# Attention on TensorE in rounds of two score units, with the transposes four units behind

**Profiler page.** How to read it: one execution, slowest core, us unless ns; L and a number is a source line. 1 busy time by engine, 2 the same in 40 slices (tenths; PEclk the granted TensorE clock), 3 DMA queues, 4 the chain that set the end, 5 groups by cost and what they waited for, 6 DMA issues and landing times. The chain is left out here.

```text
span 2831.7 us, 42197 instructions
## 1 busy us (share of the span) xinstructions
PE 2777.1 (98%) x14906; PEld 2206.2 (78%) x14906; DVE 1630.2 (58%) x2447; ACT 1392.1 (49%) x2624; POOL 535.7 (19%) x642
## 2 busy tenths in 40 slices
PE   7999999999999999999999999999999999999998
PEld 6777777777776888888888888888877777777775
DVE  4866866866757443434344434444766666666666
ACT  4866866866867343434343343434434334334331
POOL 2211211211211030302021111203121321321300
PEclk9999999999999999999999999999999999999999
DMA  5323323333334310101010101031100010010001
GB/s 173 85 76 99 97 76 83 104 85 83 92 86 153 111 53 0 52 0 52 0 52 0 52 0 52 15 132 61 49 34 16 30 45 16 30 45 16 30 30 45
DMA packets 51778, 163.48 MB, mean 58 GB/s; under 512 B 8608, under 2 KB 8608, under 8 KB 41888
## 3 DMA queue, kind: packets, MB, share of 16 engines
q1 hardware_dynamic: 51616, 161.26, 18.5%
HBM read 85.73 MB, written 25.17 MB: 39 GB/s over the span
## 5 line engine op out<-in xcount | busy, mean ns | idle before, releaser
L716 PE MATMUL bank<-h,up 128*128 128x512 f32 x6144 | 1434.1, 391 | 10.1 <-issue 10.1
L716 PEld LDWEIGHTS bank<-h,up 128*128 128x128 f32 x6144 | 1149.8, 188 | 253.8 <-issue 14.4
L421 ACT ACTIVATE P<-bank,negmax 128x512 f32<-128x512 f32 x512 | 352.7, 691 | 108.3 <-DVE negmax L410 102.3
L410 DVE TENSOR_REDUCE negmax<-bank 128x1 f32<-128x512 f32 x512 | 341.0, 681 | 83.3 <-PE bank L405 83.3
L733 ACT ACTIVATE act<-bank 128x512 f32<-128x512 f32 x256 | 152.7, 597 | 480.3 <-PE bank L716 342.3
L742 PE MATMUL bank<-hidden,dn 128*128 128x512 f32 x1536 | 367.9, 389 | 0.0
L772 DVE TENSOR_TENSOR prod<-bank,act 128x512 f32<-128x512 f32 x128 | 88.5, 692 | 472.9 <-PE bank L716 472.9
L742 PEld LDWEIGHTS bank<-hidden,dn 128*128 128x128 f32 x1536 | 288.1, 188 | 60.3 <-issue 0.4
L428 PE MATMUL bank<-ident,P 128*128 128x128 f32 x2048 | 309.7, 274 | 10.7 <-ACT ss L293 5.7
L428 PEld LDWEIGHTS bank<-ident,P 128*128 128x128 f32 x2048 | 249.7, 141 | 80.8 <-issue 14.1
L944 ACT ACTIVATE act<-hid 128x512 f32<-128x512 f32 x128 | 80.9, 632 | 365.6 <-DVE hid L969 365.6
(11 more groups left out here) (107 smaller groups left out, 2775.1 us busy)
## 6 DMA issues: line engine op xcount, KB each, us to landing
QK<-stage SPq DMA_DIRECT2D x384, 128.0 KB, 2.4
xn<-x SPq DMA_DIRECT2D x24, 1024.0 KB, 4.9
xr<-x SPq DMA_DIRECT2D x24, 1024.0 KB, 4.8
x<-xr SPq DMA_DIRECT2D x16, 1024.0 KB, 3.9
rawB<-wB SPq DMA_DIRECT2D x16, 768.0 KB, 5.9
rawC<-wC SPq DMA_DIRECT2D x16, 512.0 KB, 3.4
out<-xr SPq DMA_DIRECT2D x7, 1024.0 KB, 4.3
rawD<-wD SPq DMA_DIRECT2D x8, 512.0 KB, 5.8
```

What stands on the lines that cost most here:

```text
L410: dve.reduce_max(negmax[:, n:n + 1], bank[S_BANK[n % 3]][:, :], AX.X, negate=True).then_inc(s_nm, 1)
L421: act_.activation(P[:, n % 4], bank[S_BANK[n % 3]][:, :], ACT.Exp, bias=negmax[:, n:n + 1], accum_out=sums[:, n // UN % 2, c:c + 1]).then_ ...
L716: mm = pe.matmul(bank[to][:, :], up[:, p, a, D * half + 128 * kt:D * half + 128 * kt + 128], h[:, par, c, kt], start=(k == 0), stop=(k == 11))
```

**Old kernel.**

| | before |
|---|---|
| median of 3 runs | 2833.4 us (2832.78 to 2834.79) |
| profiled execution, its own time | 2833.47 us |
| span of its profile | 2831.7 us |
| TensorE busy | 2777.1 us (98%) |
| VectorE busy | 1630.2 us (58%) |
| ScalarE busy | 1392.1 us (49%) |
| transposes of P (L428), 2048 | 309.7 us busy, 274 ns each |
| projections of Q and K (L350), 720 | 249.6 us busy, 431 ns each |
| scores (L405), 512 | 217.1 us busy, 425 ns each |

**Computes.**

```python
def _attention(x, W_q, W_k, W_v, W_o):
    b, l, dm = x.shape
    d_head = dm // N_HEADS
    scale = sqrt(N_HEADS / dm)
...
    attn = jax.nn.softmax(scale * jnp.einsum('bnqd,bnkd->bnqk', q, k), axis=-1)
    o = jnp.einsum('bnqk,bnkd->bnqd', attn, v)
    o = o.transpose(0, 2, 1, 3).reshape(b, l, dm)
    return o @ W_o.T
...
x = x + a_alpha * _attention(_ada_rmsnorm(x, t, attn_gamma_w, attn_beta_w), W_q, W_k, W_v, W_o)
x = x + f_alpha * _swiglu(_ada_rmsnorm(x, t, ffn_gamma_w, ffn_beta_w), gate_w, hidden_w, out_w, out_b)
# then the second layer: RMS norm, up projection, val * gelu(gate), quantized down projection
```

**Patch.** TensorE goes through the units two at a time: two scores, then the transposes of units n - 4 and n - 3 (eight), then four projection matmuls in three of four rounds, and the 32 matmuls with V in the fourth. The number of each kind of matmul stays the same. The lag of the transposes is 4 in place of 3, and that of the multiplication by V 12 in place of 11; the norm's two uses of a transpose bank come one unit later, ahead of the round's scores. The sums' transposes move from the third unit of a group to the fourth. ScalarE exponentiates unit n before it copies the transposes of n - 4, where it copied first; the V projection between the last transposes comes in two parts of six matmuls in place of three of four.

```diff
-LAG = 3
+LAG = 4
 VLAG = LAG + 8
 N_SLOT = LAG + 2
 ROWS_SLOT = LAG + 8
...
-VALUE_PARTS = ((0, 0), (0, 0), (0, 0), (0, 0), (0, 4), (0, 0), (0, 0), (0, 0))
-PROJECT = (2, 2, 2, 2, 0, 2, 2, 0)
+VALUES_AT = 4
+PROJECT = (4, 0, 4, 0, 0, 0, 4, 0)
...
         def pe_A(pe, b, last):
-            for n in range(NU):
+            for n in range(0, NU, 2):
                 g, u = n // UN, n % UN
-                if n >= 3:
-                    scores(pe, b, n)
-                if n == N_SLOT + 1:
-                    pe.wait_ge(s_rc, 4 * (b + 1) + 1)
-                if n == ROWS_SLOT + 1:
-                    pe.wait_ge(s_nr, b + 2)
-                if n >= LAG:
-                    transpose(pe, b, n - LAG)
-                if u == 3 and g > 0:
-                    sums_to_features(pe, jobs, b, g - 1)
...
                 if n == N_SLOT:
                     pe.wait_ge(s_evV, NU // 2 * b + (n - LAG) // 2)
                     norm_sum(pe, b + 1, T_BANK[1])
                 if n == ROWS_SLOT:
                     pe.wait_ge(s_evV, NU // 2 * b + (n - LAG) // 2)
                     norm_rows(pe, b + 1, T_BANK[1])
-                first, end = VALUE_PARTS[n % 8]
-                if n >= VLAG and first < end:
-                    values(pe, b, (n - VLAG) // 8, first, end)
-            for n in range(NU - LAG, NU):
-                transpose(pe, b, n)
+                for m in (n, n + 1):
+                    if m >= 3:
+                        scores(pe, b, m)
+                if n >= LAG:
+                    transpose(pe, b, n - LAG)
+                    if n == N_SLOT:
+                        pe.wait_ge(s_rc, 4 * (b + 1) + 1)
+                    if n == ROWS_SLOT:
+                        pe.wait_ge(s_nr, b + 2)
+                    transpose(pe, b, n + 1 - LAG)
+                if u == 4 and g > 0:
+                    sums_to_features(pe, jobs, b, g - 1)
+                if g < 2 or not last:
+                    project(g, u)
+                if n >= VLAG and n % 8 == VALUES_AT:
+                    values(pe, b, (n - VLAG) // 8)
+            for i in range(2):
+                for n in (NU - LAG + 2 * i, NU - LAG + 2 * i + 1):
+                    transpose(pe, b, n)
                 if not last:
-                    i = n - (NU - LAG)
-                    project_v(pe, jobs, b, 0, 4 * i, 4 * i + 4)
+                    project_v(pe, jobs, b, 0, 6 * i, 6 * i + 6)
...
         def act_A(act_, b, last):
             for n in range(NU):
-                if n >= LAG and (n - LAG) % 2 == 0:
-                    evacuate(act_, b, n - LAG)
+                if n == ROWS_SLOT:
+                    norm_copy(act_, b + 1, T_BANK[1])
                 if n >= 3:
                     probs(act_, b, n)
-                if n == ROWS_SLOT:
-                    norm_copy(act_, b + 1, T_BANK[1])
+                if n >= LAG and n % 2 == 0:
+                    evacuate(act_, b, n - LAG)
...
+            evacuate(act_, b, NU - 4)
...
         def dve_A(dve, b, last):
             for n in range(NU):
+                if n == N_SLOT:
+                    norm_start(dve, b + 1, T_BANK[1])
                 if n >= 3:
                     neg_max(dve, b, n)
-                if n >= LAG and (n - LAG) % 2 == 1:
+                if n >= LAG and n % 2 == 1:
                     evacuate(dve, b, n - LAG)
...
-                if n == N_SLOT:
-                    norm_start(dve, b + 1, T_BANK[1])
```

More of the change, by code:

```diff
@@ L442, in evacuate, with values @@
                 eng.tensor_copy(to, src).then_inc(s_evV, 1)
-        def values(pe, b, k, first=0, last=4):
+        def values(pe, b, k):
             g = k // 2
[L448 to L456, removed]
+            pe.wait_ge(s_evA, NU // 2 * b + 4 * k + 4)
+            pe.wait_ge(s_evV, NU // 2 * b + 4 * k + 4)
+            if k == 0:
+                for i in range(2):
+                    pe.wait_ge(s_pjf[i], jobs_before(b, i))
+            if k % 2 == 0:
+                at_least(pe, s_of, GR * b + g)
+            for kt in range(4):
                 for hh in range(4):
@@ L461, in values @@
                                    start=(kt == 0), stop=(kt == 3))
-            if last == 4:
-                mm.then_inc(s_PV, 1)
+            mm.then_inc(s_PV, 1)
         def sums_to_features(pe, jobs, b, g):
@@ L519, in pe_A, with project @@
             jobs = JOBS_LAST if last else JOBS_TILE
-            for n in range(NU):
-                g, u = n // UN, n % UN
-                if n >= 3:
-                    scores(pe, b, n)
-                if n == N_SLOT + 1:
-                    pe.wait_ge(s_rc, 4 * (b + 1) + 1)
-                if n == ROWS_SLOT + 1:
-                    pe.wait_ge(s_nr, b + 2)
-                if n >= LAG:
-                    transpose(pe, b, n - LAG)
-                if u == 3 and g > 0:
-                    sums_to_features(pe, jobs, b, g - 1)
[L532 to L538, removed]
+            def project(g, u):
+                plan = PROJECT * 2
+                k, stop = sum(plan[:u]), sum(plan[:u + 1])
+                if k < min(stop, 12):
+                    project_qk(pe, jobs, b, g, 0, k, min(stop, 12))
+                if max(k, 12) < stop:
+                    project_qk(pe, jobs, b, g, 1, max(k, 12) - 12, stop - 12)
+            for n in range(0, NU, 2):
+                g, u = n // UN, n % UN
                 if n == N_SLOT:
```

**Outcome.** The edit cost 1.4% of the run time.

| | before | after |
|---|---|---|
| median | 2833.09 us (2832.58 to 2834.79) | 2873.2 us (2869.66 to 2873.84) |
| ratio | | 1.0138, 95% interval 1.012 to 1.0156 |
| span of the profile | 2831.7 us | 2871.2 us |
| TensorE busy | 2777.1 us (98%) | 2794.5 us (97%) |
| VectorE, ScalarE busy | 1630.2, 1392.1 us | 1632.2, 1390.3 us |

The kernel became slower by 40 us, 1.4%, and VectorE and ScalarE are busy for as long as before. Nearly all of it is lost in the attention stage. The last output projection of that stage starts at 903.91 us before and at 941.66 us after, 37.75 of the 39.5 us between the spans.

A forecast was written before the change was run, and what follows sets the result against it. The prediction took TensorE to bound the attention loop, with ScalarE close behind. Its terms, 15 - 5 - 8 + 2 = +4 us, gave 2837 us, with a range of 2814 to 2862.

The forecast's parts named there:

- The blocks of a round are 0.09 us longer, counted as 15 us: TensorE's attention rounds: grouped blocks take 2.37 us against 2.28; 28 us in all, counted as about 15 us lost.
- The wait behind the norm's broadcast goes, 5 us back: Transposes after the norm's broadcast wait 0.7 us for ScalarE; work put between should give back about 5 us.
- A longer lag takes away waits, 8 us back: Attention loop: the larger lag removes some unnamed waits, estimated at 1 us per batch element, 8 us.
- New waits of the second score of a round for an exponential, 2 us: A round's second score needs an exponential with 2.6 us of lead, where it had 3.4; adds about 2 us.
- Slower is the likeliest, 2837 us: Whole kernel: 2837 us; chance 0.40 of slower by over 0.2%, 0.26 within 0.2%, 0.34 faster by over 0.2%.

The follow-up runs named there:

- the two kernels with single units: Kernel before with single units and a lag of four, 2855.46 us; the same with the multiplication by V also one unit later, 2850.19 us.
- the interleaved rounds: Changed kernel with each round's order put back to score, four transposes, score, four transposes, then projections or V matmuls: 2886.0 us, ratio 1.0188.

**Why the prediction was wrong.**

The main cause of the 40 us is that TensorE, which before ran with hardly a wait, now waits for VectorE and ScalarE. The loads of the scores waited 32.1 us for exponentials (2.4 before) and the loads of the transposes 15.7 us for ScalarE's copies (6.8 before). 17 of the 40 us go back to the order of work on VectorE alone: with three of its side jobs moved one or two units later, and nothing else, the kernel took 2856.3 us (2851.4 to 2861.3) in place of 2873.2. That part is shown; how the other 23 us divide is read from traces and was not tested.

How that comes about is seen in the kernel after. VectorE works in program order. The lag went from three to four, so its copies moved from even to odd units, while its side jobs kept their units. The low part of O, in unit 10, used to stand behind a copy; now it stands between two maxima ahead of the copy, and it waits for ScalarE first. Timeline of the kernel after, VectorE and TensorE:

```profile
433.78 0.69 DVE L497 TENSOR_TENSOR O<-Of,O 128x512 fp32r<-128x512 f32 x1 [0.44 <-ACT O L492]
434.39 0.68 DVE L410 TENSOR_REDUCE negmax<-bank 128x1 f32<-128x512 f32 x1
434.99 0.68 DVE L442 COPY PT<-bank 128x512 f32<-128x512 f32 x1
435.81 0.63 PE L428 MATMUL bank<-ident,P 128*128 128x128 f32 x4 [0.27 <-DVE PT L442]
```

Only behind that copy can the next transposes use the bank. The same happens to scores at the start of a group, where the low part of the staged K comes ahead of two maxima (same kernel):

```profile
421.61 0.69 DVE L381 SCALAR_TENSOR_TENSOR stage<-bank,stage 128x512 fp32r<-128x512 f32 x1 [0.54 <-ACT stage L375]
422.22 1.28 DVE L410 TENSOR_REDUCE negmax<-bank 128x1 f32<-128x512 f32 x2
422.93 0.39 PE L405 MATMUL bank<-QK 96*128 96x512 f32 x1
422.93 0.69 ACT L421 ACTIVATE P<-bank,negmax 128x512 f32<-128x512 f32 x1
423.76 0.50 PE L405 MATMUL bank<-QK 96*128 96x512 f32 x1 [0.45 <-ACT P L421]
```

The second score of the round starts 0.83 us behind the first, where 0.23 is usual. It needs the exponential (and so the maximum) of a unit whose score was issued at 420.59 us, one round before; VectorE reached that unit's maximum 1.6 us later, at 422.22 us.

Point by point:

- *The blocks of a round are 0.09 us longer, counted as 15 us.* Wrong. The 0.88 us of eight transposes, read from one place of the trace before, held a wait for an exponential, as the prediction itself allowed. In the kernel after they took 0.80 us, a round with projections 2.28 us, the same as two units. With VectorE's jobs moved, eight units took 10.22 us against 10.20 before. The term is 0.
- *The wait behind the norm's broadcast goes, 5 us back.* Half right. It fell from 5.0 us to 0.2 on the matmuls and from 7.2 to 2.6 on their loads, but a new one of 6.6 us appeared at the norm's other use of the bank, whose sums now stand right behind the transposes of the round before.
- *A longer lag takes away waits, 8 us back.* Wrong in sign; this is one of the two steps that failed. With the lag of four alone and single units, the kernel took 2855.5 us, 23 us more than before. A longer lag gives the exponential more time, but the transposes hardly waited for it (0.7 us on their loads before). It moves the copies against the side jobs and brings them closer to the matmuls with V.
- *New waits of the second score of a round for an exponential, 2 us.* The mechanism was right and the size was off, the other failed step: 13.7 us on the matmuls and 32.1 on their loads. The prediction compared average leads, 2.6 us against 3.4, and not the worst unit of a group, in which VectorE and ScalarE have side jobs.
- *Slower is the likeliest, 2837 us.* The side held, at ten times the size, and 2873.2 us lies outside the range up to 2862. The side was luck: only the 15 us of longer blocks put the sum above zero, and the blocks turned out no longer than before. Without that term the sum is -11 us, on the faster side.

How the rest divides is only partly settled. The lag alone costs 17 to 23 us, by the two kernels with single units. With rounds and VectorE's jobs moved 23 us remain. The profiled execution of that kernel was its fastest, and its last output projection starts 19.8 us later than before. About 9 us of that were lost in the first seven batch elements. In the middle ones it is 0.66 us each in units 4 to 16, where the norm's sums wait, and 0.52 us in units 16 to 24, where a second score waits for ScalarE. Another 5.9 us were lost in the last batch element (100.5 us against 94.57), whose second half has no projections and whose scores wait 4.8 us. And 4.8 us go back to the clock: it fell to 0.50 in three loops, and the twelve units around each took 1.6 us more. No run took these one by one, so the causes inside them stay open. Nor was a lag of three with rounds tried.

The Trainium skill, page "Perfetto Trace Analysis", section Identifying the Most-Contended Engine, says that the busy share of matmuls is no good measure of TensorE's headroom, and that the share of peak arithmetic and the weight loads' share are better. This trace agrees: TensorE's busy time rose by 17 us while it did the same matmuls, and that of its loads by 6 (2206.2 to 2212.1 us, 78% and 77% of the spans). Most of the waits stood in the rows of its loads.

**What to carry to other kernels.**

When a lag or an unroll of one engine changes, read the other engines' programs again as sequences: a job that stood behind a copy may now stand ahead of it, and a parity is enough. Size a pipeline's lead by the worst unit, with all its side jobs and their cross-engine waits, not by the average round. A block's length read from one place of a trace needs a second place, or a look at its single instructions, before it carries a term of the sum. And a wait that is taken away at one semaphore can come back at the next, as the interleaved rounds showed: 13.4 us of score waits went, and 22.8 us of transpose waits came.

**What the runs showed of the hardware.**

- Kinds of matmul can be mixed or grouped at no net cost here. A score, four transposes and two projection matmuls, twice over, take 2 x 1.14 us, and two, eight and four of them take 2.28 us, although the transposes' operands are f32 and the projections' fp32r.
- Four transposes ahead of a projection hold TensorE for 0.36 us, eight for 0.80 us, so the last four of a block of eight cost about 0.44 us. The gain of the longer projection block (1.01 us, not 2 x 0.54) just covers that. Start by start, a transpose takes 0.11 us and a matmul of 512 columns 0.23 us. The first matmul behind transposes starts early, 0.03 us behind the last of them, and the second comes 0.32 us later, so that the sum stays the same.
- The profile's mean for one transpose is 274 ns before and 275 ns after, while their starts are 0.11 us apart. That duration isn't time for which TensorE is held.
- TensorE's granted clock can fall inside the attention loop. In the kernels with rounds TensorE stands still for about 1 us ahead of the norm's sums in every batch element, and then does eight matmuls of one column, 0.91 us. In the kernel after, the clock fell from 1.00 to 0.50 for 3.4 us behind one such place, and with VectorE's jobs later behind three. The twelve units around a fall took 1.6 us more. The kernel before and the two with single units and a lag of four, where no wait stands ahead of those sums, have no such fall in their attention loops, although the latter have waits of 0.9 and 1.0 us elsewhere. That this wait brings the fall is read from this, not tested.
